# Cross-attention and quantised feed-forward on one core: GpSimd's subtractions written as additions, constants moved, one pair of products reordered

**Profile.** One profiled execution on the slowest core, in us unless ns is written; L12 is line 12 of the kernel. 1 busy time (PEld: TensorE's weight loads), 2 busy tenths in 40 slices (PEclk: granted clock), 3 DMA queues, 4 the chain that ended last, 5 costly groups with the idle time before them and its releaser, 6 DMA issues.

```text
span 169.1 us, 3507 instructions
## 1 busy us (share of the span) xinstructions
PE 135.7 (80%) x1203; PEld 84.3 (50%) x1211; DVE 122.8 (73%) x280; ACT 79.3 (47%) x103; POOL 105.6 (62%) x196
## 2 busy tenths in 40 slices
PE   7985687978699940979697758999888899978992
PEld 2563463543555620655355445857554353557761
DVE  3669769999999980078786925888989567775562
ACT  3111142533628520286865403655654667536860
POOL 3437605185898988989898989854836717366000
PEclk9999699999999997599999987999999999999998
DMA  4999950000000000000000000010000000101131
GB/s 128 264 369 376 283 202 4 5 1 2 2 6 1 1 6 0 0 3 0 5 2 2 0 6 0 31 33 7 32 6 33 2 0 31 37 31 60 64 99 62
DMA packets 8066, 9.28 MB, mean 55 GB/s; under 512 B 3184, under 2 KB 6000, under 8 KB 8048
## 3 DMA queue, kind: packets, MB, share of 16 engines
q1 hardware_dynamic: 5600, 6.56, 12.2%
q10 hardware_dynamic: 2448, 2.50, 4.4%
HBM read 6.82 MB, written 2.10 MB: 53 GB/s over the span
## 4 chain that ended last, share of the span: by engine, by line
PE 45%; DVE 20%; POOL 14%; issue 9%; ACT 6%; DMA 2%; SPq 1%; DVEq 0%; POOLq 0%
DVE NMAX L454 7%; PE P_S L700 6%; PE P_PJ L753 6%; PE P_S L705 5%; PE P_H L781 5%; POOL W1T L355 5%; PE P_AT L791 4%; PE P_S L791 4%; ACT HF L612 4%; PE P_AT L740 3%; PE P_QT L695 3%; PE P_PJ L829 2%; POOL YA L359 2%; DMA QT<-NMT 2%; PE P_QT L781 2%
## 5 line engine op out<-in xcount | busy, mean ns | idle before, releaser
L592 ACT ACTIVATE PR<-P_S 128x1024 f32<-128x1024 f32 x32 | 32.8, 1025 | 37.7 <-PE P_S L705 37.7
L454 DVE TENSOR_REDUCE NMAX<-P_S 128x8 f32<-128x1024 f32 x32 | 38.4, 1205 | 13.8 <-PE P_S L700 13.6
L705 PE MATMUL P_S<-QT,KT 32*128 32x512 f32 x128 | 38.0, 668 | 7.5 <-DVE NMAX L454 4.2
L700 PE MATMUL P_S<-KT,QT 32*128 32x128 f32 x512 | 38.8, 292 | 0.9 <-DVE NMAX L454 0.7
L700 PEld LDWEIGHTS P_S<-KT,QT 32*128 32x128 f32 x512 | 32.8, 194 | 2.4 <-ACT QT L597 1.9
L612 ACT ACTIVATE HF<-P_H,B,SC 128x512 f32<-128x512 f32 (+1 forms) x28 | 20.1, 716 | 18.4 <-PE P_H L781 18.2
L495 DVE TENSOR_SCALAR HM<-HF 128x512 f32<-128x512 f32 (+1 forms) x40 | 15.7, 396 | 10.3 <-ACT HF L612 9.8
L705 PEld LDWEIGHTS P_S<-QT,KT 32*128 32x128 f32 x128 | 10.3, 190 | 22.0 <-issue 18.1
L359 POOL TENSOR_SCALAR YA<-X,MV,RQ 128x256 f32<-128x256 f32 x16 | 20.1, 1256 | 1.7
L753 PE MATMUL P_PJ<-WCT,ONT 128*128 128x256 f32 x64 | 18.2, 409 | 2.9 <-DVE ONT L487 2.7
L740 PE MATMUL P_AT<-PR,V 128*32 128x512 f32 x128 | 17.0, 604 | 1.6 <-DVE X L499 1.5
(11 more groups left out here) (102 smaller groups left out, 223.3 us busy)
## 6 DMA issues: line engine op xcount, KB each, us to landing
out_x<-X SPq DMA_DIRECT2D x16, 128.0 KB, 1.8
X<-in_x SPq DMA_DIRECT2D x3, 512.0 KB, 6.0
W1R<-in_w1t ACTq DMA_DIRECT2D x2, 512.0 KB, 8.8
W2R<-in_w2t ACTq DMA_DIRECT2D x2, 512.0 KB, 7.5
QT<-NMT SPq DMA_DIRECT2D x64, 2.0 KB
V<-in_v SPq DMA_DIRECT2D x2, 256.0 KB, 7.1
KT<-in_kt SPq DMA_DIRECT2D x1, 512.0 KB, 7.0
V<-in_v SPq DMA_DIRECT2D x1, 512.0 KB, 5.2
```

Of the source, the lines that this page charges most:

```text
L454: vec.tensor_reduce(NMAX[:, b % 2, 2 * HG * j:2 * HG * (j + 1)].rearrange("p (g h) -> p g h", h=HG), P_S[:, 2 * j:2 * j + 2, :].rearrange( ...
L592: sc.activation(PR[:, b % 2, 2 * j:2 * j + 2, :], P_S[:, 2 * j:2 * j + 2, :], ACT.Exp).then_inc(pr_done, 1)
L700: return mm(P_S[:, g, hh * S:(hh + 1) * S], QT[rows, b % RING, hh, :], KT[rows, b, :], start=True, stop=True, tile_position=(32 * g, 0))
L705: return mm(P_S[:, g, :], KT[rows, b, :], QT[rows, b % RING, :, :].rearrange("p h s -> p (h s)"), start=True, stop=True, tile_position=(32 ...
```

**Old kernel.**

| what | value |
|---|---|
| time, median of 2 runs (range) | 170.47 us (169.17 to 171.76) |
| time of the profiled execution | 171.0 us |
| its span in the profile | 169.1 us |
| mean granted TensorE clock | 0.957 of full speed |
| busy: TensorE (PE) | 135.7 us, 80% |
| busy: VectorE (DVE) | 122.8 us, 73% |
| busy: GpSimd (POOL) | 105.6 us, 62% |
| busy: ScalarE (ACT) | 79.3 us, 47% |

**Computes.**

```python
# x (16,128,256); ctx (16,128,64) serves as keys and as values
x = x + attention(layernorm(x), ctx, ctx, Wc, bc)      # softmax over 128 keys, scale 1/4
y = layernorm(x)
x = x + ffn(y)
# ffn: 4-bit fake quantisation of y and of the weights
# W1_q = clip(round(W1/sw1), -8, 7)*sw1,  sw1 = max|W1|/7        (W1 1024x256)
# h    = y_q @ W1_q.T + b1_q;  h_q = clip(round(relu(h)/s2), 0, 15)*s2
# out  = h_q @ W2_q.T + b2_q                                      (W2 256x1024)
```

**Patch.** GpSimd's second norm adds a negated mean, which GpSimd computes per block, where it subtracted the mean; the weight conversion adds `-MAGIC` where it subtracted `MAGIC`. The constants `ONE` and `SEL` (now `ONES`, all ones) are written by GpSimd and not by VectorE; for this the second bias is loaded into three partitions of zeroed memory. In stage 2, first half, the maxima's products go ahead of the exponentials' products. Zero products go from 49 to 26. The first layer norm's statistics of blocks 6 to 15 are made one to two stages later, and the maximum search of the weights is split 2, 3, 3 over its stages where it was 3, 3, 2.

```diff
-        SEARCH = {1: [(0, 0), (0, 1), (0, 2)], 2: [(0, 3), (1, 0), (1, 1)], 3: [(1, 2), (1, 3)]}
+        SEARCH = {1: [(0, 0), (0, 1)], 2: [(0, 2), (0, 3), (1, 0)], 3: [(1, 1), (1, 2), (1, 3)]}
-        IDLES = {0: (2, 4), 1: (0, 4), 2: (2, 3), 3: (2, 2), 4: (2, 2), 5: (0, 3), 6: (2, 2), 7: (2, 2), 8: (2, 0)}
-        SUMS = {0: [(4, 6), (6, 8)], 1: [(8, 10)], 2: [(10, 12)], 3: [(12, 13)], 4: [(13, 14)], 5: [(14, 15)], 6: [(15, 16)]}
+        IDLES = {0: (0, 2), 1: (0, 3), 2: (2, 2), 3: (2, 1), 4: (2, 0)}
+        SUMS = {0: [(4, 6)], 1: [(6, 8)], 2: [(8, 10)], 3: [(10, 11)], 4: [(11, 12)], 5: [(12, 13)], 6: [(13, 14)], 7: [(14, 15)], 8: [(15, 16)]}
...
# gpsimd: rstd2, w_int, norm2
+                pool.tensor_scalar(NM2[:, b:b + 1], MV2[:, b, 0:1], -1.0, 0.0, ALU.mult, ALU.add).then_inc(nm2_done, 1)
-                pool.tensor_scalar(dst[at], src[at], MAGIC, 1.0, ALU.subtract, ALU.mult).then_inc(wq_done, 1)
+                pool.tensor_scalar(dst[at], src[at], -MAGIC, 1.0, ALU.add, ALU.mult).then_inc(wq_done, 1)
-                pool.tensor_scalar(YA[:, b % 2, :], X1[:, b, :], MV2[:, b, 0:1], RQ2[:, b:b + 1],
-                                   ALU.subtract, ALU.mult).then_inc(ya_done, 1)
+                pool.wait_ge(nm2_done, b + 1)
+                pool.tensor_scalar(YA[:, b % 2, :], X1[:, b, :], NM2[:, b:b + 1], RQ2[:, b:b + 1],
+                                   ALU.add, ALU.mult).then_inc(ya_done, 1)
...
# gpsimd, ahead of its stages
+            pool.memset(B12[:, NF:], 0.0).then_inc(b2_zeroed, 1)
+            pool.memset(AMX[:, :], 0.0).then_inc(amx_zeroed, 1)
+            pool.memset(ONE[:, :], 0.0).then_inc(one_zeroed, 1)
+            pool.memset(ONES[:, :], 1.0).then_inc(ones_ready, 1)
+            pool.wait_ge(one_zeroed, 1)
+            pool.memset(ONE[:, 0::32], 1.0).then_inc(ones_ready, 1)
...
# vector, ahead of its stages
-            vec.memset(ONE[:, :], 0.0).then_inc(pads_ready, 1)
-            vec.memset(SEL[:, :], 0.0).then_inc(sel_zeroed, 1)
-            dve.wait_ge(sel_zeroed, 1)
-            for row in (0, 32, 64):
-                vec.memset(SEL[row:row + 1, :], 1.0).then_inc(sel_ready, 1)
-            dve.wait_ge(pads_ready, 4)
-            vec.memset(ONE[:, 0::32], 1.0).then_inc(pads_ready, 1)
...
# scalar: load_biases
-                act.dma_start(B12[:, NF:], b2.rearrange("(a n) -> a n", a=1).to_broadcast([S, D])).then_inc(bias_in, 16)
+                act.wait_ge(b2_zeroed, 1)
+                act.dma_start(B12[0:96:32, NF:], b2.rearrange("(a n) -> a n", a=1).to_broadcast([3, D])).then_inc(bias_in, 16)
...
# tensor: scores is split into exponents and maxima
             def scores(p, j):
+                if (p, j) == (2, 0):
+                    maxima(p, j)
+                    exponents(p, j)
+                else:
+                    exponents(p, j)
+                    maxima(p, j)
...
# tensor: idle
-                if p == 4 and place == 1:
-                    pe.wait_ge(mx_done, 1)
-                if p == 5 and place == 1:
-                    pe.wait_ge(scales, 2)
...
-            for _ in range(11):
+            for _ in range(10):
                 zeros(P_PJ)
```

More of the change, by code:

```diff
@@ L71, in xattn_ffn @@
         VE2 = sb("VE2", [S, NB], f32)
+        NM2 = sb("NM2", [S, NB], f32)
         RS2 = sb("RS2", [S, NB], f32)
@@ L95, in xattn_ffn @@
         ONE = sb("ONE", [128, 96], bf16)
-        SEL = sb("SEL", [96, 128], bf16)
+        ONES = sb("ONES", [96, 128], bf16)
         TOT = sb("TOT", [96, D], f32)
@@ L141, in xattn_ffn @@
         proj_done, x1_done = sem("proj_done"), sem("x1_done")
-        st2_done, mv2_done, ve2_done, rs2_done, rq2_done = (sem(n) for n in ("st2_done", "mv2_done", "ve2_done", "rs2_done", "rq2_done"))
+        st2_done, mv2_done, ve2_done, nm2_done, rs2_done, rq2_done = (sem(n) for n in ("st2_done", "mv2_done", "ve2_done", "nm2_done", "rs2_done", "rq2_done"))
         ya_done, yb_done, yr_done = sem("ya_done"), sem("yb_done"), sem("yr_done")
@@ L149, in xattn_ffn @@
         cs_done, tot_done, cor_done, bias_steps = sem("cs_done"), sem("tot_done"), sem("cor_done"), sem("bias_steps")
-        sel_zeroed, sel_ready = sem("sel_zeroed"), sem("sel_ready")
+        one_zeroed, ones_ready, b2_zeroed, amx_zeroed = (sem(n) for n in ("one_zeroed", "ones_ready", "b2_zeroed", "amx_zeroed"))
         sent = [sem("sent0"), sem("sent1")]
@@ L163, in xattn_ffn @@
         UNITS = {p: [p - 11] if 11 <= p <= 14 else [] for p in range(NB)}
-        SEARCH = {1: [(0, 0), (0, 1), (0, 2)], 2: [(0, 3), (1, 0), (1, 1)], 3: [(1, 2), (1, 3)]}
+        SEARCH = {1: [(0, 0), (0, 1)], 2: [(0, 2), (0, 3), (1, 0)], 3: [(1, 1), (1, 2), (1, 3)]}
         SCALE = {5: [(0, 0), (0, 1)], 6: [(0, 2), (0, 3)], 7: [(1, 0)], 8: [(1, 1)], 9: [(1, 2), (1, 3)]}
-        IDLES = {0: (2, 4), 1: (0, 4), 2: (2, 3), 3: (2, 2), 4: (2, 2), 5: (0, 3), 6: (2, 2), 7: (2, 2), 8: (2, 0)}
-        SUMS = {0: [(4, 6), (6, 8)], 1: [(8, 10)], 2: [(10, 12)], 3: [(12, 13)], 4: [(13, 14)], 5: [(14, 15)], 6: [(15, 16)]}
+        IDLES = {0: (0, 2), 1: (0, 3), 2: (2, 2), 3: (2, 1), 4: (2, 0)}
+        SUMS = {0: [(4, 6)], 1: [(6, 8)], 2: [(8, 10)], 3: [(10, 11)], 4: [(11, 12)], 5: [(12, 13)], 6: [(13, 14)], 7: [(14, 15)], 8: [(15, 16)]}
         ROOTS = {p + 1: SUMS[p] for p in SUMS}
-        ROOT_OF = [0, 1, 2, 2, 3, 3, 4, 4, 5, 5, 6, 6, 7, 8, 9, 10]
+        ROOT_OF = [0, 1, 2, 2, 3, 3, 4, 4, 5, 5, 6, 7, 8, 9, 10, 11]
         turns_before = {p: sum(i in TURN for i in range(p)) for p in range(NB + 1)}
@@ L373, in _ @@
             norm1(2)
-            pool.memset(AMX[:, :], 0.0).then_inc(pads_ready, 1)
+            pool.memset(B12[:, NF:], 0.0).then_inc(b2_zeroed, 1)
[4 more added lines that the diff above has]
+            pool.memset(ONE[:, 0::32], 1.0).then_inc(ones_ready, 1)
             for p in range(NB + 4):
@@ L421, in abs_max @@
             def abs_max(w, c):
+                if w == c == 0:
+                    dve.wait_ge(amx_zeroed, 1)
                 dve.wait_ge(w_in[w][c // 2], 16)
@@ L708, in scores, with exponents @@
             def scores(p, j):
+                if (p, j) == (2, 0):
[4 more added lines that the diff above has]
+                    maxima(p, j)
+            def exponents(p, j):
                 if there(p - 2):
@@ L717, in scores, with maxima @@
                     last.then_inc(sexp_done, 1)
+            def maxima(p, j):
                 if there(p):
@@ L792, in output @@
                 if f == NF - 1:
-                    mm(o_bank(k), SEL[:, :], COR[:, :], start=False, stop=True).then_inc(o_done, 1)
+                    mm(o_bank(k), ONES[:, :], COR[:, :], start=False, stop=True).then_inc(o_done, 1)
             def whole(k, turned):
@@ L804, in whole @@
                     pe.wait_ge(cor_done, 6)
-                    pe.wait_ge(sel_ready, 3)
+                    pe.wait_ge(ones_ready, 2)
                 for f in range(NF):
```

**Effect.** The edit saved 5.3% of the run time.

| | before | after |
|---|---|---|
| time, median (range) | 170.54 us, 10 runs (168.97 to 172.69) | 161.08 us, 11 runs (160.17 to 161.91) |
| ratio to before, 95% interval | | 0.9466 (0.9427 to 0.9505) |
| profiled execution / its span | 171.0 / 169.1 us | 161.25 / 158.2 us |
| mean granted TensorE clock | 0.957 | 0.968 |

The kernel became 5.3% faster. The ratio leaves out the two executions of the kernel before that lie more than 1.5% above its fastest. In the profiled executions the span fell by 10.9 us and the time by 9.75 us: the time outside the span grew from 1.9 to 3.05 us.

A forecast was written before the change was run, and what follows sets the result against it. The prediction took GpSimd to bound the kernel where the change acts. Its terms, 4.7 + 2 + 1.5 + 2 = 10.2 us saved, gave 160.3 us, between 155 and 165.5, with a 0.90 chance of faster.

The forecast's parts named there:

- the chain before the first feed-forward turn shortens by 4.7 us: GpSimd's chain from 41 to 68 us: cheaper norms and conversions, less the new negations, save about 4.7 us net.
- Three norms save 2.1 us more: On GpSimd's chain before the first feed-forward turn, three second norms as add-multiply save about 2.1 us, within the net 4.7.
- The front comes forward by about 2 us: Before the exponentials: maxima's products first and three statistics fewer on VectorE bring everything forward about 2 us.
- The clock stays up behind a shorter stall, 1.5 us: Behind the stall before the first feed-forward turn, a shorter wait keeps TensorE's clock up, worth 1.5 us.
- The wait for the correction loses 2 us: Before the first whole output block, shrinking later GpSimd work takes 2 us off TensorE's 2.79 us wait.
- The rival: Fewer zero products lower TensorE's clock, giving back some 12 us, ending near 172 us; chances 0.07 within 2%, 0.03 slower.

**Why the prediction was right, and which of its terms were not.**

The main cause: GpSimd converts the scaled weights to whole bf16 numbers in eight instructions of 128x512, and as subtract-multiply each took 1965 ns where add-multiply takes 614 to 662 ns. With this one line changed alone in the kernel before, the time fell from 169.43 to 159.08 us (0.9373, 0.9294 to 0.9452), as far as with the whole change (161.08 us, 0.9466, and 160.74 us when measured once more). With the subtractions put back and the rest of the change kept, it was 175.52 us, 1.034 of before.

- *GpSimd sets the end where the change acts; the chain before the first feed-forward turn shortens by 4.7 us.* Right, and the mechanism is shown: TensorE's wait for GpSimd there fell from 6.83 to 1.39 us, 5.4 us. The parts were mis-sized. The prediction priced a conversion at twice the norm of half its size, 1116 ns, and saved 3.4 us for four; by the rows four save 4 x (1965 - 614) ns = 5.4 us. With the conversions alone changed the wait was already 1.44 us.
- *Three norms save 2.1 us more.* Each does run in 620 instead of 1256 ns, but both add forms together took 158.82 us and the conversion's alone 159.08 us, on one chip: nothing that can be measured. The wait before the first turn did fall further, from 1.44 to 0.33 us, but that turn then started only 0.36 us earlier (62.20 against 62.56 us), and the gain did not reach the end. The negated mean costs 216 ns for each block.
- *The front comes forward by about 2 us, by the products reordered and three statistics fewer.* This step failed. TensorE reached the first turn only 0.4 us earlier (67.98 - 6.83 against 62.16 - 1.39). The front did start earlier, most likely for a reason that the step does not name: the writing of the constants stood in VectorE's queue ahead of its first row maxima, the last of it waiting for a step of GpSimd at 9.74 us, and GpSimd now writes them. No run moved the constants alone. Those maxima started at 9.99 us before and at 7.77 us after:

```profile
9.99 1.22 DVE L454 TENSOR_REDUCE NMAX<-P_S 128x8 f32<-128x1024 f32 x1 [1.33 <-PE P_S L700]
...
7.77 2.33 DVE L465 TENSOR_REDUCE NMAX<-P_S 128x8 f32<-128x1024 f32 x2
```

  The exponentials wait for a DMA that carries these maxima, and there the lead was lost. The chain of waits before:

```profile
14.49 3.69 DMA QT<-NMT
18.23 0.66 PE P_S L705
```

and after:

```profile
12.26 5.44 DMA QT<-NMT
17.74 2.08 PE P_S L710 x4
```

  The last piece of that DMA was under way 2.2 us earlier, but took 5.44 instead of 3.69 us, so TensorE went on only 0.5 us earlier. The loads of weights and inputs are a likely reason (the 16 DMA engines' busy share was 1.06 from 15 to 19 us); no run took them away. TensorE then ran at a granted clock of 0.50, the lower of its two levels, from 19 to 24 us, where it had been at 0.77 before. Putting zero products into the gap kept the clock at 1.00 from 15 to 19 us, but the next row maximum started 0.30 us earlier only, at 22.85 us; an unaltered execution of the changed kernel had it at 22.81 us.
- *The clock stays up behind a shorter stall, 1.5 us.* Right, and more: from 68 to 76 us it was granted 0.72 before and 1.00 after, and the stretch from the first turn to the maximum of block 9 shrank from 9.28 to 6.65 us, 2.6 us. How much of this is the clock and how much GpSimd's shorter work behind the stall was not separated.
- *The wait for the correction loses 2 us.* It lost 1.5 us, from 2.79 to 1.30 us, but the clock of 0.84 behind it (100 to 110 us before) became 1.00, and the stretch around it shrank by 3.2 us. With the conversion alone changed that wait was 0.41 us. The later statistics are a likely reason for the difference: with the subtractions put back, moving them to their old stages cut this wait from 5.25 to 2.80 us. In the changed kernel itself that was not tried.
- *The rival: fewer zero products let the clock fall from 41 to 61 us.* It did not; the granted clock stayed 1.00 there, so its price of some 12 us, given without its working, was not put to the test. The clock was low at the front, but that is not shown to come from the fewer zero products: with all 49 of them and the old order of products, two runs with only add forms changed had 0.50 and 0.57 from 19 to 24 us.

So the sum, 10.2 us, came out near the 9.5 us measured partly by luck, because terms missed in both directions: the conversions and the stretch behind the stall were worth more, the front and the norms next to nothing.

**What to carry to other kernels.**

On the chain that ends last, compare the cost per element of one engine's instructions with each other: a line several times dearer than a like one on the same engine is the first to rewrite in the cheaper form, here by adding the negative of a constant. A stall of microseconds is paid again behind it at TensorE's lower clock, so price both. Work issued earlier can win little where it waits for a small DMA among large ones, here 0.5 of 2.2 us: look at when that DMA landed, not at when it was issued.

**What the runs showed of the hardware.**

- GpSimd's subtract-multiply against add-multiply: 1965 against 614 ns at 128x512 with constants, 1256 against 620 ns at 128x256 with one scalar per partition. The factor is 3.2 and 2.0, with the sizes and types unchanged within each pair. The Trainium skill ("GPSIMD Engine Reference", section 3.1) puts a body of at most two operations at 1.03 cycles per element; at its 1.2 GHz that is, as an estimate, 0.44 us for 512 elements, with two operations in either form. The 614 ns are not far above that, the 1965 ns are, so the measurement decides.
- A third instruction, the same in both kernels, is slow with the subtraction as its second operation. In the kernel before, a bias step that keeps a value between two constants, and one that adds `MAGIC` and then subtracts it, both 128x256, took:

```profile
71.17 0.40 POOL L312 TENSOR_SCALAR TB<-B 128x256 f32<-128x256 f32 x1
...
79.15 1.09 POOL L316 TENSOR_SCALAR TB<-TB 128x256 f32<-128x256 f32 x1
```

  No run wrote this step with an addition in place of the subtraction.
- A conversion of 512 elements in a partition (614 ns) cost no more than a norm of 256 (620 ns), so doubling the norm to price the conversion was too dear by 0.5 us each.
- TensorE's granted clock after idling: 0.72 over the 8 us behind a stall of 6.83 us, and 0.54 in 15 to 19 us and 0.50 in 19 to 24 us around a wait of 4.00 us. With waits of 3.19 to 3.28 us at the same place, three runs of the kernel before's front had 0.77, 0.57 and 0.50 in 19 to 24 us. The Trainium skill ("TensorE: Matmul & The Clock Gate", Part 1) has an idle array at 1.2 GHz and a busy one at 2.4 GHz; the rows at 0.50 and 1.00 agree.
